# A mixture-of-experts layer on one core: expert blocks of 512 rows instead of 256, with the up-projections first, then the next rows' transposes, then the down-projection tile by tile

## The chip, the cores and the metric

The kernel runs on one core of a Trainium2 chip. The metric is the time of one execution on the device, in microseconds (us). Engines are named as in the profile: PE is TensorE's matmul side (PEld its weight loads), DVE is VectorE, ACT is ScalarE, POOL is GpSimd and SP is SyncE, which here only issues transfers.

## The reference

For 8 batches of 512 tokens of width 256, an attention layer without softmax is followed by a layer of 8 experts, of which every token takes two:

```python
x = x + ga * attention(layernorm(x) * (1 + ca) + sa)
h = layernorm(x) * (1 + cb) + sb
logits = h @ gate_w.T                       # 8 experts, the two best per token, weights wte
for e in range(8):
    t = silu(h @ w1[e].T) * (h @ w3[e].T)   # 256 -> 1024, twice: the up-projections
    out = out + wte[:, e:e + 1] * (t @ w2[e].T)   # 1024 -> 256: the down-projection
x = x + gb * out
```

## The kernel before, in words

The first part (attention, layer norms, routing; up to about 230 us of the span) writes each token's row twice into a table `xg` in HBM, in the region of each of its two experts. The change leaves this part's code as it is. Behind each region's rows, rows of padding are written (`pad`), one block long.

The second part goes through the experts and, inside an expert, through its rows in blocks of `BLK` = 256 rows (two tiles of 128), with one block of 128 rows (`tail_block`) where an odd tile is left. Each engine runs its own loop; semaphores tie them together. In a block `g`:

- SP loads the rows of block g + 1 into `rows` once block g's have been transposed (`load_rows`).
- PE transposes rows into `ps7` (`turn`), ACT copies them to `xhi` and DVE writes the rest, `xlo` (`turned`). All matrices are kept as a high and a low part, so that each product is three matmuls: high by high, and the two cross terms.
- For each of the 8 slices `f` of the hidden width, `up(g, f)` issues 12 matmuls (two projections, three products, two halves of the inner dimension) with `BLK` moving columns. ACT takes the silu of one half (`sg`), DVE multiplies with the other (`hf`), ACT copies to `hhi` (`high`), and DVE writes `hlo` (`low`).
- `down(g, f)` issues three matmuls for each of the two row tiles, with a piece of `hhi` or `hlo` as the stationary matrix and 256 columns of weights moving. Before the change `down` runs `LAG` = 3 slices behind `up`, and the next block's transposes (`turn(g + 1)`) stand ahead of the last `up`.
- DVE scales the result (`gated`), and POOL adds the rows into `out` by an indirect transfer for each tile (`finish`) and gathers the gate rows of the next block (`gates`).

During the first block of an expert, ACT and DVE also split the next expert's weights from `raw` into `whi` and `wlo` (`high_weights`, `low_weights`), in 8 chunks, and ACT's queue refills `raw`. The two experts of a pair use the weight buffers 0 and 1 in turn. The number of blocks of each expert comes from a small table `tab` that DVE computes from the counts; every engine reads it at run time.

In the profiled execution 32 blocks of 256 rows and 3 of 128 rows run: each expert has four blocks, and the second, fourth and seventh have a 128-row block behind them. This is the stretch of the trace from 234.56 us to 846 us.

Of the kernel before, what the change touches and what calls it, by code (L numbers as in the profile page):

```python
# [16 lines left out]
P = 128  # L17
# [5 lines left out]
BLK = 256  # L23
# [6 lines left out]
LAG = 3  # L30
# [61 lines left out]
def blocks_of(v):  # L92


    full = ((v >> 1) & 31).with_bounds(min_val=1, max_val=B * S // BLK)
    return full, v & 1, v >> 6


def experts(eng, tab, expert):


    def pair(e, last):
        v = [eng.value_load(tab[0:1, bass.ds(e + half, 1)], min_val=2, max_val=64 * 64 - 1) for half in range(2)]
        for half in range(2):
            expert(e + half, half, not (last and half), *blocks_of(v[half]))

    with eng.Fori(0, E // 2 - 1) as m:
        pair(m * 2, False)
    pair(E - 2, True)


def adaln_moe_kernel(nc, x, modc_in, modb_in, attp, cst, we, out):
    _, CW = constants()
    ctx = ExitStack()
    with ctx:
# [10 lines left out]
        xg = nc.dram_tensor("xg", [E * CAP, RW], F32, kind="Internal").ap()  # L126
# [96 lines left out]
        hf = sb("hf", [P, NF, BLK])  # L223
# [101 lines left out]
        def _(sp):  # L325
# [75 lines left out]
            def expert(e, half, more, full, tail, g0):  # L401
# [4 lines left out]
                n = full + tail  # L406
                if more:
                    pad(sp, e + 1)
                with sp.If(n > 1):
                    with sp.Fori(1, n) as k:  # L410
                        load_rows(e * CAP + k * BLK, g0 + k)
                if more:
                    hold(sp, pad_st, e * 16 + 32)
                    load_rows((e + 1) * CAP, g0 + n)
                else:
                    load_rows(0, g0 + n)
                    hold(sp, row_ld, (g0 + n) * 16 + 16)
                    hold(sp, add_st, (g0 + n) * 32)
# [5 lines left out]
        def _(pe):  # L424
# [132 lines left out]
            def expert(e, half, more, full, tail, g0):  # L557
                hi, lo = whi[half], wlo[half]
                hold(pe, wp_l, (e + 1) * NCH)

                def up(g, f):

                    pe.wait_ge(hf_r, g * NF + f + 1)
                    for n_, o in enumerate((0, BLK)):
# [24 lines left out]
                def hidden(g, c_, n):  # L589

                    pe.wait_ge(hf_r, g * NF + c_ * NTF + NTF + 4)
                    for j in range(NTF):
                        mm = pe.transpose(ps[2 * c_][:, j * P:(j + 1) * P],
                                          hf[:, 2 * c_ + j // NT, j % NT * P:(j % NT + 1) * P], ident)
                    mm.then_inc(gu_ps, n)

                def tail_block(g):
# [4 lines left out]
                    pe.wait_ge(hf_r, g * NF + 4)  # L602
                    for c_ in range(2):
                        for n_ in range(2):
# [7 lines left out]
                            if c_ == 1 and n_ == 0:  # L612
                                hidden(g, 0, 1)
                    turn(g + 1)
                    for f in range(NF):
# [4 lines left out]
                        if f == 0:  # L620
                            pe.wait_ge(y_r, g + 1)
# [7 lines left out]
                with pe.Fori(0, full) as k_:  # L629
                    g = g0 + k_  # L630
                    pe.wait_ge(xh_r, g + 1)
                    for f in range(NF):
                        if f == NF - 1:
                            turn(g + 1)
                        up(g, f)
                        if f >= LAG:
                            down(g, f - LAG)
                    for f in range(NF - LAG, NF):
                        down(g, f)
                with pe.If(tail > 0):  # L640
                    tail_block(g0 + full)
# [8 lines left out]
        def _(act):  # L650
# [106 lines left out]
            def expert(e, half, more, full, tail, g0):  # L757

                def high(g, f):
                    act.wait_ge(hf_r, g * NF + f + 1 + 4)  # L760
                    act.activation(hhi[:, f, :], hf[:, f, :], ACT.Copy).then_inc(hi_r, 1)  # L761
# [7 lines left out]
                def block_(g, first):  # L769
                    for f in range(NF):  # L770
# [3 lines left out]
                        act.activation(sg[:, f % 2, :], ps[f % 4][:, 0:BLK], ACT.Silu).then_inc(sg_r, 1)  # L774
                        if first and more and f < NCH - 1:
                            if f == 0:
                                hold(act, raw_ld, (e + 2) * (16 * NCH))
                            high_weights(1 - half, f)
                            if f:
                                refill(f - 1)  # L780
                    turned(g + 1)
                    high(g, NF - 1)
                    if first and more:
                        high_weights(1 - half, NCH - 1)
                        refill(NCH - 2)
                        refill(NCH - 1)

                def tail_block(g):


                    def gate(c_, n, m):
                        act.wait_ge(gu_ps, g * NF + n)
                        act.activation(hf[:, NTF + 2 * c_:NTF + 2 * c_ + 2, :].rearrange("p a b -> p (a b)"), ps[2 * c_][:, :],
                                       ACT.Silu).then_inc(sg_r, m)
# [11 lines left out]

                block_(g0, True)
                with act.If(full > 1):
                    with act.Fori(1, full) as k:
                        block_(g0 + k, False)  # L810
                with act.If(tail > 0):
                    tail_block(g0 + full)
# [5 lines left out]
        def _(dve):  # L818
# [241 lines left out]
            tlink(dve.tensor_scalar(tabf[:, 1, :], tabf[:, 2, :], float(NT - 1), None, ALU.add))  # L1060
            tlink(dve.tensor_copy(tabi[:, :], tabf[:, 1, :]))
            tlink(dve.tensor_scalar(tab[:, 0:E], tabi[:, :], NT.bit_length() - 1, None, ALU.logical_shift_right))
            tlink(dve.tensor_copy(tabf[:, 3, :], tab[:, 0:E]))
            tlink(dve.tensor_tensor_scan(tabf[:, 0, :], c("ones")[:, 0:E], tabf[:, 3, :], 0.0, ALU.mult, ALU.add))
            tlink(dve.tensor_tensor(tabf[:, 1, :], tabf[:, 0, :], tabf[:, 3, :], ALU.subtract))
            dve.scalar_tensor_tensor(tab[:, 0:E], tabf[:, 1, :], 64.0, tabf[:, 2, :], ALU.mult, ALU.add).then_inc(tab_r, 1)
# [5 lines left out]
            def turned(g):  # L1072

                dve.wait_ge(xh_r, g + 1)
                dve.tensor_tensor(xlo[:, :, :].rearrange("p k n -> p (k n)"), ps[7][:, :],
                                  xhi[:, :, :].rearrange("p k n -> p (k n)").bitcast(F32), ALU.subtract).then_inc(xT_r, 1)
# [3 lines left out]
            def expert(e, half, more, full, tail, g0):  # L1080

                def low(g, f):
                    dve.wait_ge(hi_r, g * NF + f + 1)
                    dve.tensor_tensor(hlo[:, f, :], hf[:, f, :], hhi[:, f, :].bitcast(F32), ALU.subtract)\  # L1084
                       .then_inc(hs_r, 1)

                def block_(g, first):
                    for f in range(NF):
# [3 lines left out]
                        dve.tensor_tensor(hf[:, f, :], ps[f % 4][:, BLK:2 * BLK], sg[:, f % 2, :], ALU.mult)\  # L1092
                           .then_inc(hf_r, 1)
                        if first and more and f < NCH - 1:
                            low_weights(1 - half, f, (e + 1) * NCH + f + 1).then_inc(wp_l, 1)
                    low(g, NF - 1)
                    turned(g + 1)
                    if first and more:
                        low_weights(1 - half, NCH - 1, (e + 2) * NCH).then_inc(wp_l, 1)
                    gated(g, NT)  # L1100

                def gated(g, tiles):

                    dve.wait_ge(gb_ld, g * 32 + 32)
# [205 lines left out]
```

## Time and profile before

| | us |
|---|---|
| median of 3 runs | 856.75 (855.09 to 856.92) |
| the profiled execution, its own time | 860.55 |
| its span in the profile | 858.9 |
| PE busy in the span | 795.0 (93%) |
| DVE busy | 487.0 (57%) |
| ACT busy | 364.2 (42%) |
| POOL busy | 329.4 (38%) |

The profiled execution took 860.55 us, of which 858.9 lie in the span, so a difference in the span is a difference in the time. It is 3.8 us above the median of the runs. Since PE is busy 93% of the span, what counts is how densely PE works, and where it waits.

### The profile page before, as it was taken

Reading aid. Unit: us, or ns where it says so; the run is one execution under the profiler, and the core shown is the slowest. Engines: PE = TensorE matmul, PEld = TensorE weight load, DVE = VectorE, ACT = ScalarE, POOL = GpSimd, SP = SyncE. Lnnn points to the kernel's source line nnn. Section 1 sums busy time; section 2 is a strip of 40 time slices with the busy share of each in tenths; the row PEclk is TensorE's granted clock in tenths of the full one; section 3 lists DMA queues with packets and bytes.
Section 4 is the critical chain, followed back from the end, with each engine's and each line's share of the span. In section 5 each row is a group of like instructions: output and inputs, shape, how many; then the busy total and the mean of one; then the engine's idle time right before and its main releaser. Section 6 shows DMA issues by size and latency. Waiting matters only on the chain.

```text
span 858.9 us, 18025 instructions
## 1 busy us (share of the span) xinstructions
PE 795.0 (93%) x5944; PEld 739.3 (86%) x5945; DVE 487.0 (57%) x1350; ACT 364.2 (42%) x782; POOL 329.4 (38%) x357
## 2 busy tenths in 40 slices
PE   5999999985479999999999999999999999999993
PEld 3867777754379999998999999899999999999993
DVE  4667777767755456445545744564474465444442
ACT  3444444524344355335434534454363354433441
POOL 1222555546632343225224432532344222343441
PEclk9999999996589999999999999999999999999997
DMA  9501222232663236224522722462263212232231
GB/s 354 190 2 44 95 93 93 94 114 93 225 195 76 50 69 178 42 58 105 135 61 38 193 49 49 83 169 49 50 184 53 57 35 49 38 51 49 38 54 19
DMA packets 42915, 78.87 MB, mean 92 GB/s; under 512 B 6770, under 2 KB 26810, under 8 KB 42626
## 3 DMA queue, kind: packets, MB, share of 16 engines
q0 software_dynamic: 17664, 26.66, 16.5%
q1 hardware_dynamic: 18308, 32.97, 12.0%
q10 hardware_dynamic: 6912, 18.88, 7.3%
q8 instruction: 13, 0.21, 0.1%
q14 instruction: 18, 0.15, 0.1%
HBM read 54.96 MB, written 24.31 MB: 92 GB/s over the span
## 4 chain that ended last, share of the span: by engine, by line
PE 80%; DVE 6%; issue 4%; ACT 2%; POOL 2%; DMA 1%; DVEq 0%; SPq 0%; ACTq 0%; POOLq 0%
PE ps L570 42%; PE ps L583 21%; PE ps L528 4%; PE ps L511 3%; PE ps L608 2%; PE ps L553 2%; POOL xg L1182 2%; PE ps L526 1%; DVE st L830 1%; PE ps L477 1%; ACT xn L658 1%; PE ps L459 1%; PE ps L624 1%; DMA xg<-kv,slot_last 1%; DMA rows<-xg 1%
## 5 line engine op out<-in xcount | busy, mean ns | idle before, releaser
L570 PE MATMUL ps<-xhi,whi 128*128 128x256 f32 x1024 | 211.0, 288 | 9.1 <-issue 9.1
L570 PE MATMUL ps<-xlo,whi 128*128 128x256 f32 x1024 | 206.3, 283 | 0.0
L570 PE MATMUL ps<-xhi,wlo 128*128 128x256 f32 x1024 | 205.7, 282 | 0.0
L774 ACT ACTIVATE sg<-ps 128x256 f32<-128x256 f32 x256 | 98.4, 384 | 235.1 <-PE ps L570 225.6
L1092 DVE TENSOR_TENSOR hf<-ps,sg 128x256 f32<-128x256 f32 x256 | 108.5, 424 | 146.7 <-ACT sg L774 138.9
L570 PEld LDWEIGHTS ps<-xhi,whi 128*128 128x128 f32 x1024 | 158.5, 191 | 10.9 <-issue 10.7
L1084 DVE TENSOR_TENSOR hlo<-hf,hhi 128x256 fp32r<-128x256 f32 x256 | 108.6, 424 | 100.2 <-ACT hhi L761 100.2
L570 PEld LDWEIGHTS ps<-xlo,whi 128*128 128x128 f32 x1024 | 158.6, 190 | 0.0
L570 PEld LDWEIGHTS ps<-xhi,wlo 128*128 128x128 f32 x1024 | 158.5, 191 | 0.0
L761 ACT ACTIVATE hhi<-hf 128x256 fp32r<-128x256 f32 x256 | 106.8, 417 | 89.5 <-DVE hf L1092 88.5
L583 PE MATMUL ps<-whi,hlo 128*128 128x256 f32 x512 | 144.7, 283 | 0.0
L583 PE MATMUL ps<-whi,hhi 128*128 128x256 f32 x512 | 144.2, 282 | 0.0
L583 PE MATMUL ps<-wlo,hhi 128*128 128x256 f32 x512 | 143.6, 280 | 0.0
L1241 POOL DMA_INDIRECT out<-ysb,rowid x70 | 116.1, 1659 | 22.4 <-issue 21.5
L1236 POOL COPY rowid<-meta 128x2 int32<-128x2 int32 x35 | 6.5, 185 | 307.6 <-DVE ysb L1107 307.6
L583 PEld LDWEIGHTS ps<-wlo,hhi 128*128 128x128 f32 x512 | 96.8, 189 | 0.0
L583 PEld LDWEIGHTS ps<-whi,hhi 128*128 128x128 f32 x512 | 96.8, 189 | 0.0
L583 PEld LDWEIGHTS ps<-whi,hlo 128*128 128x128 f32 x512 | 96.7, 189 | 0.0
L1228 POOL DMA_INDIRECT gbr<-gbscr,meta x70 | 72.0, 1028 | 25.4 <-issue 21.0
L1182 POOL DMA_INDIRECT xg<-h,slot x56 | 57.1, 1019 | 53.0 <-DVE h L962 35.8
L969 DVE TENSOR_TENSOR wlo<-raw,whi 128x768 fp32r<-128x768 f32 x64 | 60.9, 956 | 7.4 <-ACT whi L672 7.2
L672 ACT ACTIVATE whi<-raw 128x768 fp32r<-128x768 f32 x64 | 53.1, 836 | 0.0
(181 smaller groups left out, 933.1 us busy)
## 6 DMA issues: line engine op xcount, KB each, us to landing
raw<-we ACTq DMA_DIRECT2D x48, 384.0 KB
rows<-xg SPq DMA_DIRECT2D x36, 256.0 KB, 2.8
raw<-we SPq DMA_DIRECT2D x16, 384.0 KB
out<-X SPq DMA_DIRECT2D x8, 512.0 KB, 4.4
modb<-modscr SPq DMA_DIRECT2D x8, 384.0 KB, 3.9
X<-x SPq DMA_DIRECT2D x1, 2560.0 KB, 18.5
xg<-padt SPq DMA_DIRECT2D x8, 266.0 KB, 3.2
X<-x SPq DMA_DIRECT2D x3, 512.0 KB, 11.9
```

Source lines behind the costliest of these rows:

```text
L528: mm = pe.matmul(o, gT[:, k, j * P:(j + 1) * P], owg[:, k, :], start=False, stop=(k == KH - 1))
L570: mm = pe.matmul(ps[f % 4][:, o:o + BLK], a[:, at:at + P], b_[:, k, :], start=(k == 0 and a is hi and b_ is xhi), stop=(k == KH - 1 and b_ ...
L583: mm = pe.matmul(ps[4 + t][:, 0:D], a[:, f, t * P:(t + 1) * P], b_[:, at:at + D], start=(f == 0 and a is hhi and b_ is hi), stop=(f == NF ...
L672: act.activation(whi[dst][:, bass.ds(chunk * WC, WC)], raw[:, bass.ds(chunk * WC, WC)], ACT.Copy)\
L761: act.activation(hhi[:, f, :], hf[:, f, :], ACT.Copy).then_inc(hi_r, 1)
L774: act.activation(sg[:, f % 2, :], ps[f % 4][:, 0:BLK], ACT.Silu).then_inc(sg_r, 1)
L969: return dve.tensor_tensor(wlo[dst][:, bass.ds(chunk * WC, WC)], raw[:, bass.ds(chunk * WC, WC)], whi[dst][:, bass.ds(chunk * WC, WC)].bit ...
L1084: dve.tensor_tensor(hlo[:, f, :], hf[:, f, :], hhi[:, f, :].bitcast(F32), ALU.subtract)\
L1092: dve.tensor_tensor(hf[:, f, :], ps[f % 4][:, BLK:2 * BLK], sg[:, f % 2, :], ALU.mult)\
L1182: pool.indirect_dma_start(xg, bass.IndirectOffsetOnAxis(ap=slots(b, q)[:, n:n + 1], axis=0), routed_rows(b, q)[:, n % NJ, :], None)\
L1228: pool.indirect_dma_start(gbr[:, t, :], None, gbscr, bass.IndirectOffsetOnAxis(ap=meta[:, t, E + 1:E + 2].bitcast(I32), axis=0))\
L1241: pool.indirect_dma_start(out, bass.IndirectOffsetOnAxis(ap=rowid[:, t:t + 1], axis=0), ysb[:, t, :], None, bounds_check=B * S - 1, oob_is ...
```

## The change

The block becomes 512 rows (four tiles). All eight `up` of a block are issued first, with 512 moving columns and two pairs of PSUM banks in turn instead of four shared banks. Then PE waits until the block before has been scaled, and transposes the next block's rows into `ps6` and `ps7` (8 transposes instead of 4). Then comes the down-projection, tile by tile: tiles 0 and 1 (accumulated in `ps4` and `ps5`), a wait until the transposed rows have left `ps6` and `ps7`, and tiles 2 and 3 in those banks. DVE scales and POOL adds each tile when it is done. The splitting of the next expert's weights is spread over every second slice and the end of the first block. What is left of an expert's rows after the blocks of 512 goes through up to three 128-row blocks. Loads of rows, of their metadata and the padding are 512 rows long.

```diff
-BLK = 256
+BLK = 512
 def turn(g):
                 pe.wait_ge(row_ld, g * 16 + 16)
                 for k in range(KH):
                     for t in range(NT):
-                        mm = pe.transpose(ps[7][:, k * BLK + t * P:k * BLK + (t + 1) * P], rows[:, t, k * P:(k + 1) * P],
-                                          ident)
+                        mm = pe.transpose(ps[6 + k][:, t * P:(t + 1) * P], rows[:, t, k * P:(k + 1) * P], ident)
 def up(g, f):
-                                mm = pe.matmul(ps[f % 4][:, o:o + BLK], a[:, at:at + P], b_[:, k, :],
+                                mm = pe.matmul(ps[f % 2 * 2 + n_][:, :], a[:, at:at + P], b_[:, k, :],
-                def down(g, f):
-                    pe.wait_ge(hs_r, g * NF + f + 1)
-                    if f == 0:
-                        pe.wait_ge(y_r, g + 1)
-                    at = (2 * KH * F) + f * D
-                    for t in range(NT):
+                def down(g, t, fs):
+                    for f in fs:
+                        if t == 0:
+                            pe.wait_ge(hs_r, g * NF + f + 1)
+                        at = (2 * KH * F) + f * D
...
                     for f in range(NF):
-                        if f == NF - 1:
-                            turn(g + 1)
                         up(g, f)
-                        if f >= LAG:
-                            down(g, f - LAG)
-                    for f in range(NF - LAG, NF):
-                        down(g, f)
+                    pe.wait_ge(y_r, t0 + k_ * NT + 1)
+                    turn(g + 1)
+                    for t in range(2):
+                        down(g, t, range(NF - 1))
+                    for t in range(2):
+                        down(g, t, range(NF - 1, NF))
+                    pe.wait_ge(xT_r, g + 2)
+                    for t in range(2, NT):
+                        down(g, t, range(NF))
                 with pe.If(tail > 0):
-                    tail_block(g0 + full)
+                    with pe.Fori(0, tail) as k_:
+                        tail_block(g0 + full + k_, t0 + full * NT + k_)
...
 # ACT
             def turned(g):
                 act.wait_ge(tp_ps, g + 2)
-                act.activation(xhi[:, :, :].rearrange("p k n -> p (k n)"), ps[7][:, :], ACT.Copy).then_inc(xh_r, 1)
+                for k in range(KH):
+                    ins = act.activation(xhi[:, k, :], ps[6 + k][:, :], ACT.Copy)
+                ins.then_inc(xh_r, 1)
...
-                        if first and more and f < NCH - 1:
+                        if first and more and f % 2:
+                            prepare(f // 2)
+                    high(g, NF - 1)
                     turned(g + 1)
-                    high(g, NF - 1)
 # DVE
             def turned(g):
                 dve.wait_ge(xh_r, g + 1)
+                for k in range(KH):
+                    ins = dve.tensor_tensor(xlo[:, k, :], ps[6 + k][:, :], xhi[:, k, :].bitcast(F32), ALU.subtract)
+                ins.then_inc(xT_r, 1)
...
                     low(g, NF - 1)
                     turned(g + 1)
-                    gated(g, NT)
+                    for t in range(NT):
+                        if first and more:
+                            prepare(NF // 2 + t)
+                        gated(g, t, t0 + t, NT)
 # POOL
+            def finish(g, n, tiles, following, next_tiles):
                 pool.tensor_copy(rowid[:, :], meta[:, :, E:E + 1].bitcast(I32).rearrange("p t o -> p (t o)")).then_inc(id_r, 1)
                 hold(pool, id_r, g + 1)
-                if following is not None:
-                    weights_of(following)
-                for t in range(NT):
+                for t in range(tiles):
+                    hold(pool, y_r, n + t + 2)
+                    if t == tiles - 1 and following is not None:
+                        weights_of(following)
```

DVE's chain that computes `tab` loses one small operation and gains three.

The order of the instructions shows the change best on PE, at the end of a block. Before, this is PE from the last slices of a 256-row block to its end (L570 is `up`, L583 `down`, L553 the transposes; four more groups of three L583 follow):

```order
L570 MATMUL ps<-xlo,whi 128x256 x2
L583 MATMUL ps<-whi,hhi 128x256
L583 MATMUL ps<-whi,hlo 128x256
L583 MATMUL ps<-wlo,hhi 128x256
L583 MATMUL ps<-whi,hhi 128x256
L583 MATMUL ps<-whi,hlo 128x256
L583 MATMUL ps<-wlo,hhi 128x256
L550 ISA
L553 MATMUL ps<-C,rows 128x128 x4
L563 REGISTER_ALU
L570 MATMUL ps<-xhi,whi 128x256 x2
```

Now the same place of a 512-row block (L572 is `up`, L584 `down`, L556 the transposes, L633 the wait for the scaled block before, L553 that for the loaded rows):

```order
L572 MATMUL ps<-xhi,wlo 128x512 x2
L572 MATMUL ps<-xlo,whi 128x512 x2
L633 ISA
L553 ISA
L556 MATMUL ps<-C,rows 128x128 x8
L584 MATMUL ps<-whi,hhi 128x256
L584 MATMUL ps<-whi,hlo 128x256
L584 MATMUL ps<-wlo,hhi 128x256
```

The transposes have moved from ahead of the last `up` to behind it, and all 96 matmuls of the down-projection stand behind the transposes.

On DVE, before, this is the end of an expert's first block (L1092 writes `hf`, L1084 `hlo`, L1075 `xlo`, L969 `wlo`, L1107 scales):

```order
L1092 TENSOR_TENSOR hf<-ps,sg 128x256
L1084 TENSOR_TENSOR hlo<-hf,hhi 128x256
L1074 REGISTER_ALU
L1075 TENSOR_TENSOR xlo<-ps,xhi 128x512
L968 ISA
L969 TENSOR_TENSOR wlo<-raw,whi 128x768
L1104 ISA
L1107 REGISTER_ALU
L1107 SCALAR_TENSOR_TENSOR ysb<-ps,meta,gbr 128x256
```

Now, from the last slice's product on (L1109 writes `hf`, L1098 `hlo`, L1089 `xlo`, L979 `wlo`, L1126 scales; three more pairs of L979 and L1126 follow):

```order
L1109 TENSOR_TENSOR hf<-ps,sg 128x512
L978 REGISTER_ALU
L979 TENSOR_TENSOR wlo<-raw,whi 128x768
L1098 TENSOR_TENSOR hlo<-hf,hhi 128x512
L1087 REGISTER_ALU
L1089 TENSOR_TENSOR xlo<-ps,xhi 128x512 x2
L978 REGISTER_ALU
L979 TENSOR_TENSOR wlo<-raw,whi 128x768
L1123 ISA
```

A chunk of the next weights now stands between the last product and the last `hlo`, and `xlo` takes two operations.

## Rows read from the trace of the kernel before

**Rows 1.** The page: granted clock in 40 slices, chain by engine

```profile
PEclk9999999996589999999999999999999999999997
PE 80%; DVE 6%; issue 4%; ACT 2%; POOL 2%; DMA 1%; DVEq 0%; SPq 0%; ACTq 0%; POOLq 0%
```

**Rows 2.** The chain that ended last, start us, us: second and third expert

```profile
349.71 5.74 PE ps L570 x48
356.18 1.43 PE ps L570 x12
364.46 2.84 PE ps L583 x24
...
405.87 1.40 PE ps L570 x12
414.76 5.69 PE ps L570 x48
```

**Rows 3.** The timeline of ACT, start us, us: `turned`, once in each block

```profile
347.19 0.59 ACT L751 ACTIVATE xhi<-ps 128x512 fp32r<-128x512 f32 x1
382.36 0.59 ACT L751 ACTIVATE xhi<-ps 128x512 fp32r<-128x512 f32 x1
412.25 0.59 ACT L751 ACTIVATE xhi<-ps 128x512 fp32r<-128x512 f32 x1
447.13 0.59 ACT L751 ACTIVATE xhi<-ps 128x512 fp32r<-128x512 f32 x1
```

**Rows 4.** Matmuls of 512 columns: two pieces of the chain, two of PE's timeline

```profile
22.29 5.46 PE ps L511 x24
167.34 2.76 PE ps L477 x12
...
386.09 0.63 PE L608 MATMUL ps<-whi,xlo 128*128 128x512 f32 x2
388.42 0.62 PE L608 MATMUL ps<-wlo,xhi 128*128 128x512 f32 x2
```

**Rows 5.** PE's timeline: the transposes for the first and the second block

```profile
229.59 1.09 PE L553 MATMUL ps<-C,rows 128*128 128x128 f32 x4 [3.16 <-DMA rows<-xg]
234.56 0.79 PE L570 MATMUL ps<-xhi,whi 128*128 128x256 f32 x2 [3.89 <-issue]
254.17 1.11 PE L553 MATMUL ps<-C,rows 128*128 128x128 f32 x4 [4.66 <-DMA rows<-xg]
```

**Rows 6.** SP's timeline, then the chain, up to the second block's start

```profile
224.39 0.38 SPq L380 DMA_DIRECT2D rows<-xg  x1
...
248.46 5.67 DMA rows<-xg
255.28 2.56 PE ps L570 x12
257.85 3.64 PE ps L583 x24
```

**Rows 7.** Timelines of PE, ACT and DVE in the 128-row block

```profile
394.40 0.39 PE L624 MATMUL ps<-whi,hhi 128*128 128x256 f32 x1 [0.47 <-DVE hlo L1121]
...
391.83 0.60 ACT L751 ACTIVATE xhi<-ps 128x512 fp32r<-128x512 f32 x1 [1.12 <-PE ps L553]
...
392.46 0.69 DVE L1075 TENSOR_TENSOR xlo<-ps,xhi 128x512 fp32r<-128x512 f32 x1 [0.31 <-ACT xhi L751]
393.66 0.69 DVE L1121 TENSOR_TENSOR hlo<-ps,hhi 128x512 fp32r<-128x512 f32 x1 [0.51 <-ACT hhi L798]
```

**Rows 8.** The chain between the sixth and the seventh expert

```profile
691.00 1.90 issue
692.89 7.42 PE ps L570 x48
```

**Rows 9.** Timelines of DVE and POOL after the last matmul

```profile
846.10 0.88 DVE L1107 SCALAR_TENSOR_TENSOR ysb<-ps,meta,gbr 128x256 f32<-128x256 f32 x2 [0.56 <-PE ps L583]
...
850.17 1.58 POOL L1241 DMA_INDIRECT out<-ysb,rowid  x1 [0.30 <-issue]
```

More of the change, by code:

```diff
@@ L29 @@
 RAT = 3
-LAG = 3
 CAP = B * S + BLK
@@ L92, in blocks_of @@
 def blocks_of(v):
-    full = ((v >> 1) & 31).with_bounds(min_val=1, max_val=B * S // BLK)
-    return full, v & 1, v >> 6
+    again = ((v >> 2) & 15).with_bounds(min_val=0, max_val=B * S // BLK - 1)
+    return again, v & (NT - 1), (v >> 6) & 127, v >> 13
 def experts(eng, tab, expert):
     def pair(e, last):
-        v = [eng.value_load(tab[0:1, bass.ds(e + half, 1)], min_val=2, max_val=64 * 64 - 1) for half in range(2)]
+        v = [eng.value_load(tab[0:1, bass.ds(e + half, 1)], min_val=0, max_val=128 * 128 * 64 - 1) for half in range(2)]
         for half in range(2):
@@ L125, in adaln_moe_kernel @@
         gbscr = nc.dram_tensor("gbscr", [B, D], F32, kind="Internal").ap()
[L126 removed]
+        xg = nc.dram_tensor("xg", [E * CAP + BLK, RW], F32, kind="Internal").ap()
         C = sb("C", [P, sum(n for _, n in CW.values())])
@@ L399, in _, with expert @@
             sp.wait_ge(tab_r, 1)
-            def expert(e, half, more, full, tail, g0):
+            def expert(e, half, more, again, tail, g0, t0):
                 for s in scat_end:
@@ L552, in turn, with expert @@
                     for t in range(NT):
-                        mm = pe.transpose(ps[7][:, k * BLK + t * P:k * BLK + (t + 1) * P], rows[:, t, k * P:(k + 1) * P],
-                                          ident)
+                        mm = pe.transpose(ps[6 + k][:, t * P:(t + 1) * P], rows[:, t, k * P:(k + 1) * P], ident)
                 mm.then_inc(tp_ps, 1)
-            def expert(e, half, more, full, tail, g0):
-                hi, lo = whi[half], wlo[half]
+            def expert(e, half, more, again, tail, g0, t0):
+                hi, lo, full = whi[half], wlo[half], again + 1
                 hold(pe, wp_l, (e + 1) * NCH)
@@ L563, in up @@
                     pe.wait_ge(hf_r, g * NF + f + 1)
-                    for n_, o in enumerate((0, BLK)):
+                    for n_ in range(2):
                         for a, b_ in ((hi, xhi), (lo, xhi), (hi, xlo)):
@@ L755, in _, with expert, prepare @@
             act.wait_ge(x1_st, 16 * B)
-            def expert(e, half, more, full, tail, g0):
+            def expert(e, half, more, again, tail, g0, t0):
                 def high(g, f):
-                    act.wait_ge(hf_r, g * NF + f + 1 + 4)
-                    act.activation(hhi[:, f, :], hf[:, f, :], ACT.Copy).then_inc(hi_r, 1)
+                    act.wait_ge(hf_r, g * NF + f + 1 + 2)
+                    act.activation(hhi[:, f, :], hf[:, f % 2, :], ACT.Copy).then_inc(hi_r, 1)
+                def prepare(n):
+                    if n == 0:
+                        hold(act, raw_ld, (e + 2) * (16 * NCH))
+                    high_weights(1 - half, n)
+                    if n:
+                        refill(n - 1)
                 def refill(n):
@@ L805, in tail_block @@
                     high_half(1, NF)
+                full = again + 1
                 block_(g0, True)
-                with act.If(full > 1):
+                with act.If(again > 0):
                     with act.Fori(1, full) as k:
@@ L811, in expert @@
                 with act.If(tail > 0):
-                    tail_block(g0 + full)
+                    with act.Fori(0, tail) as k:
+                        tail_block(g0 + full + k)
             experts(act, tab, expert)
@@ L1074, in turned, with expert, prepare, block_ @@
                 dve.wait_ge(xh_r, g + 1)
-                dve.tensor_tensor(xlo[:, :, :].rearrange("p k n -> p (k n)"), ps[7][:, :],
-                                  xhi[:, :, :].rearrange("p k n -> p (k n)").bitcast(F32), ALU.subtract).then_inc(xT_r, 1)
+                for k in range(KH):
+                    ins = dve.tensor_tensor(xlo[:, k, :], ps[6 + k][:, :], xhi[:, k, :].bitcast(F32), ALU.subtract)
+                ins.then_inc(xT_r, 1)
             turned(0)
-            def expert(e, half, more, full, tail, g0):
+            def expert(e, half, more, again, tail, g0, t0):
                 def low(g, f):
                     dve.wait_ge(hi_r, g * NF + f + 1)
-                    dve.tensor_tensor(hlo[:, f, :], hf[:, f, :], hhi[:, f, :].bitcast(F32), ALU.subtract)\
+                    dve.tensor_tensor(hlo[:, f, :], hf[:, f % 2, :], hhi[:, f, :].bitcast(F32), ALU.subtract)\
                        .then_inc(hs_r, 1)
-                def block_(g, first):
+                def prepare(n):
+                    low_weights(1 - half, n, (e + 1) * NCH + n + 1).then_inc(wp_l, 1)
+                def block_(g, t0, first):
                     for f in range(NF):
@@ L1128, in tail_block @@
                     low_half(1)
-                    gated(g, 1)
-                block_(g0, True)
-                with dve.If(full > 1):
+                    gated(g, 0, n_, 1)
+                full = again + 1
+                block_(g0, t0, True)
+                with dve.If(again > 0):
                     with dve.Fori(1, full) as k:
-                        block_(g0 + k, False)
+                        block_(g0 + k, t0 + k * NT, False)
                 with dve.If(tail > 0):
-                    tail_block(g0 + full)
+                    with dve.Fori(0, tail) as k:
+                        tail_block(g0 + full + k, t0 + full * NT + k)
             experts(dve, tab, expert)
```

119 lines of the change are left out of this document (59 added, 60 removed).

## The prediction

> **What bounds the kernel now.** I read the page first. PE carries 80% of the chain that ended last, and its granted clock is full everywhere but around slices 10 to 12 (about 200 to 260 us) and at the very end [rows 1]. So the second part is a stream of matmuls, and three things count: the time from one matmul to the next, PE's few waits, and what lies behind the last matmul. The chain in order of time gives the first. In the second expert 48 matmuls of `up` take 5.74 us, 12 take 1.43, and 24 of `down` 2.84; in the third expert 48 of `up` take 5.69 and 12 take 1.40 [rows 2]. That is 117 to 120 ns for 256 columns. ACT's `turned` comes once in a block, so its distances are block times: two blocks take 35.17 us in the second expert and 34.88 in the third [rows 3]. Nearly all of it is matmuls: of 17.58 us for one block, 96 of `up` take 5.74 + 4 x 1.43 = 11.46, 48 of `down` 2 x 2.84 = 5.68, and 0.44 is left for the four transposes and their seams. PE's longest wait in this part is 4.66 us ahead of the second block's transposes, for rows whose transfer began at 248.46 us and took 5.67 [rows 5, 6].
>
> **The change, part by part.**
>
> *Blocks.* Every expert has four blocks of 256 now, so it gets two of 512 with nothing over; the three blocks of 128 rows stay three. That makes 16 blocks of 512. Products and columns stay the same.
>
> *Wider `up`.* 192 matmuls of 256 columns (two blocks) become 96 of 512. Two blocks' `up` take 22.92 us in the second expert (11.46 twice) and 2 x (5.69 + 4 x 1.40) = 22.58 in the third, mean 22.75. The trace has no 512-column `up`, but it has others of that width: 5.46/24 = 227 ns, 2.76/12 = 230 ns, and in the 128-row block 10 in 2.33 us (386.09 to 388.42), 233 ns [rows 4]. I take the middle one, which is also nearest in kind (L477: weights stationary, activations moving). 96 x 0.230 = 22.08 saves 0.67 us; 227 would save 0.96, 233 0.38. The gain is small because the columns pass at about 2.2 per ns at either width. There are as many transposes as before, with one seam fewer, about 0.1 us. Together 0.77 us a block, 16 blocks: **-12.3** (between -7.7 and -17).
>
> *Moved transposes, and the wait for `xlo`.* Call the end of the last `up` T. PE transposes until about T + 0.9. Tiles 0 and 1 take 48 x 0.118 = 5.7 us, to T + 6.6, and only then must `xlo` be done. The chain, with a 512-column operation at 0.6 us on ACT and 0.69 on DVE [rows 7]: silu to T + 0.65; product to T + 1.4; in an expert's first block a weight chunk on ACT, then `high`, to T + 2.6; two copies to `xhi`, T + 3.9; two `xlo`, T + 5.3. That leaves 1.3 us in a first block and, without the chunk, some 2.3 us in a second. The last `hlo`, at about T + 3.3, is wanted after 42 matmuls, at T + 5.9. Inside the `up` phase a pair of banks is needed again one `up` (2.76 us) after it was filled and is free after 1.4. So this term is **0**, hidden under `down`; where a chain outruns its cover, each us costs up to 16. POOL's four adds at 1.6 us and four gathers fit into a block of 34 us, and the wait for the scaled block before (L633) was met some 20 us earlier. All transposes and `down` are queued behind it.
>
> *The first blocks.* The second block's rows are now wanted after eight wide `up` (22.1 us, and about 2 more at the lower clock), near 259 us. From 248.46 that gives them 10.5 us, against 5.67 for half the bytes; twice that, 11.3, is the worst. The wait of 4.66 goes. Behind it the clock was at its lower level: 12 `up` took 2.56 us instead of 1.40, 24 `down` 3.64 instead of 2.84 [rows 6], and the transposes some 0.4 more: 2.4 us that go too. **-7.1** (-4 if the rows come late).
>
> The first block's start moves the other way. Its rows were asked for at 224.39 us [rows 6] and PE transposed at 229.59; then it stood 3.89 us until 234.56, for the table and its branches [rows 5]. The second 256 KB take 0.8 to 5.2 us more. With the middle of that, eight slow transposes and a second copy still fit almost into the present 3.89 us. Two more small operations in the table's chain cost 0.4. **+0.8** (0.4 to 4).
>
> *The 128-row blocks.* Here the transposes' chain is on the path: `xhi` begins at 391.83, `xlo` at 392.46, the second `hlo` ends at 394.35, and PE waits for it until 394.40 [rows 7]. Now: four more transposes, begin of `xhi` 392.18; two copies, 393.38; two `xlo`, 394.76; `hlo`, 395.45. PE goes on at 395.5, 1.1 us later. Three blocks: **+3.3**. PE's stall there grows from 0.47 to 1.2 us. After a stall of 1.90 the clock was low for a while, and 48 `up` took 7.42 instead of 5.7 us [rows 8]; after 0.47 it stayed. If 1.2 us is enough, it is 3 x 1.7 = 5 us more.
>
> *The end.* After the last matmul DVE scales two tiles (0.88 us), and POOL issues two adds of 1.6, the second at 850.17 [rows 9]. Of this, one tile's scaling and one add remain; the add would start near 847.6. **-2.6**.
>
> Sum: -12.3 - 7.1 + 0.8 + 3.3 - 2.6 = -17.9 us on 858.9 in the profile. The same difference from the runs' median of 856.75 gives 839.
>
> **The rivals.**
>
> 1. *A chain outruns its cover (slower).* The place is the wait for `xlo` before tile 2, in every block. For it: between T and that wait ACT and DVE have ten long operations in a first block, on two engines that wait for each other. Against it: 1.3 and 2.3 us of slack by measured durations. It decides once the chain takes 2.9 us longer than worked out, since 8 x (2.9 - 1.3) + 8 x (2.9 - 2.3) = 17.6. At 4 us longer the stalls are 35 us, and the time 874.
> 2. *The wide matmul passes one column per clock.* At the lower clock level 12 matmuls of 256 columns took 2.56 us, 213 ns each, which is one column per clock at 1.2 GHz [rows 6]. At 2.4 GHz 512 columns would take 213 ns as well, a block's `up` 20.5 us, and the term would be 16 x (22.75 - 20.5 + 0.1) = -38 instead of -12.3: 813. Against it stand three kinds of 512-column matmuls at 227 to 233 ns [rows 4]. The Trainium skill ("TensorE: Matmul & The Clock Gate", "Back-to-back issue gap") gives columns over 2.4 GHz plus about 2.5 ns, 216 ns for 512 columns, which would put this case at 817. By that rule 256 columns would take 109 ns, and the trace does not agree, with 117 to 120.
> 3. *The width brings nothing.* With 237 ns for 512 columns, twice the present pace, that term is only the seams, -1.6, and the time 850.
> 4. *The edges give nothing.* The first block's rows 4 us late, part of the wait left in the second block (3 us), and the lower clock after each stall in the 128-row blocks (5 us): 839 + 3 + 3 + 5 = 850.
>
> **How the numbers follow.** Main case 0.66, with 832 to 845 as its own range; rival 1 0.06, rival 2 0.06, rival 3 0.11, rival 4 0.11. The range 832 to 850 leaves out rivals 1 and 2 and a little at its edges. A measurement of this kernel can tell about 0.2% (1.7 us). Of the cases only the first rival can be slower, and near its deciding point it would be no change: faster 0.92, same 0.02, slower 0.06.
>
> **What would show it.** In the profile after: `up` every 230 ns; 34.2 us from one `turned` to the next instead of 35.0 for two; no wait for loaded rows near 250 us and no second dip of the clock; PE without a wait at the first matmul of tile 2; about 1.2 us of stall for `hlo` in the 128-row block; one add behind the last scaling. The prediction is wrong if PE waits for `xlo` or `hf` in each block, if `up` comes every 216 or 237 ns, or if the first `up` starts after 237 us.

## The result and the profile after

The changed kernel takes 842.82 us (median of 4 runs, 841.42 to 843.87) against 855.99 of the kernel before (4 runs, 855.09 to 856.92): ratio 0.9845, interval 0.9825 to 0.9865. That is 13.2 us less, where 17.9 were forecast; 839 was predicted and 832 to 850 given as the range. In the profiled executions the span falls from 858.9 to 841.0 us, by exactly the 17.9 of the sum, but the terms are not those of the sum, and the profiled execution of before lies 3.8 us above the median of the three runs known when the prediction was made.

The page of the changed kernel, the lines that answer to [rows 1], with its costliest `up` group:

```profile
PEclk9999999997589999999999999999999999999998
PE 81%; DVE 7%; issue 4%; ACT 3%; DMA 1%; POOL 1%; DVEq 0%; ACTq 0%; SPq 0%; POOLq 0%
...
L572 PE MATMUL ps<-xhi,whi 128*128 128x512 f32 x512 | 161.9, 397 | 6.7 <-issue 6.7
```

PE still carries the chain. The 512 matmuls of a group take the place of 1024 of 256 columns [rows 2 has their pace].

The chain in order of time (start us, us), changed kernel, three stretches: the first expert, the end of the second with its 128-row block, and the sixth to the seventh expert (answers to [rows 2, 6, 8]):

```profile
235.99 24.02 PE ps L572 x96
260.00 0.87 PE ps L556 x8
260.88 11.40 PE ps L584 x96
272.27 22.39 PE ps L572 x96
...
341.51 22.41 PE ps L572 x96
363.92 0.87 PE ps L556 x8
364.79 11.31 PE ps L584 x96
376.10 4.13 PE ps L608 x18
...
389.19 22.66 PE ps L572 x96
...
679.58 1.10 issue
680.68 22.66 PE ps L572 x96
```

Read three things here. Away from the first block `up` takes 22.4 us for 96 matmuls, 233 ns each, and 22.66 only where PE stood 1.1 to 1.5 us ahead of it (third, fifth and seventh expert). The second block's transposes (260.00) follow the first block's `up` without a wait, and no dip of the clock comes after them: 96 matmuls take 22.39 from 272.27 on. And one block follows the other without a gap. What PE waited for from 225 us on:

```profile
PE ps L572 <- issue: 6.7, 4, 2.7
PE ps L556 <- DMA rows<-xg: 4.7, 1, 4.7
PE ps L623 <- DVE hlo L1137: 3.7, 3, 1.2
```

The 4.7 us for rows are the first block's, not the second's. L623 is `down` of the 128-row block.

ACT's timeline, where `turned` comes once in a block (answers to [rows 3]), and DVE's in the 128-row block (to [rows 7]):

```profile
296.59 1.07 ACT L755 ACTIVATE xhi<-ps 128x512 fp32r<-128x512 f32 x2
331.26 1.06 ACT L755 ACTIVATE xhi<-ps 128x512 fp32r<-128x512 f32 x2
365.85 1.06 ACT L755 ACTIVATE xhi<-ps 128x512 fp32r<-128x512 f32 x2
```

```profile
384.09 1.29 DVE L1089 TENSOR_TENSOR xlo<-ps,xhi 128x512 fp32r<-128x512 f32 x2 [1.23 <-ACT xhi L755]
385.29 0.68 DVE L1137 TENSOR_TENSOR hlo<-ps,hhi 128x512 fp32r<-128x512 f32 x1
```

From one `turned` to the next it is 34.67 us across the seam from the first to the second expert (by the chain 34.66 for a block in the first, 272.27 to 306.93) and 34.59 us in the second; 34.2 were forecast. In the 128-row block the two `xlo` now stand right ahead of the second `hlo`, and PE waits for that one.

A ledger from the chain, by the first `up` of an expert (before 234.56, 314.20, 397.14, 467.38, 550.08, 620.35, 692.89, 775.39; after 235.99, 306.93, 389.19, 458.77, 540.93, 610.41, 680.68, 761.96):

| stretch | before | after | difference |
|---|---|---|---|
| start to the first `up` | 234.56 | 235.99 | +1.4 |
| first expert | 79.64 | 70.94 | -8.7 |
| third, fifth, eighth expert to its last matmul | 211.1 | 208.2 | -2.9 |
| second, fourth, seventh (with a 128-row block) | 248.14 | 245.70 | -2.4 |
| sixth expert and the gap behind it | 72.54 | 70.27 | -2.3 |
| behind the last matmul | 12.9 | 9.9 | -3.0 |

### The profile page after: what moved, and what is told of

It is laid out like the page before. It is cut to its first block, busy times and chain, and to the rows that moved or that the text cites. A ratio compares the mean times of both kernels' runs of the same rounds, so it can differ in the third digit from the quotient of the medians.

```text
span 841.0 us, 13821 instructions
## 1 busy us (share of the span) xinstructions
PE 783.8 (93%) x4424; PEld 659.2 (78%) x4425; DVE 456.1 (54%) x1100; ACT 323.4 (38%) x530; POOL 302.9 (36%) x318
## 3 DMA queue, kind: packets, MB, share of 16 engines
q1 hardware_dynamic: 21124, 36.20, 13.2%
## 4 chain that ended last, share of the span: by engine, by line
PE 81%; DVE 7%; issue 4%; ACT 3%; DMA 1%; POOL 1%; DVEq 0%; ACTq 0%; SPq 0%; POOLq 0%
PE ps L572 43%; PE ps L584 21%; PE ps L531 4%; PE ps L514 3%; PE ps L556 2%; PE ps L608 2%; PE ps L529 1%; DVE st L840 1%; PE ps L480 1%; ACT xn L661 1%; PE ps L462 1%; DMA rows<-xg 1%; DVE stc L901 1%; PE ps L523 1%; ACT gT L733 1%
## 5 line engine op out<-in xcount | busy, mean ns | idle before, releaser
L572 PE MATMUL ps<-xhi,whi 128*128 128x512 f32 x512 | 161.9, 397 | 6.7 <-issue 6.7
L787 ACT ACTIVATE sg<-ps 128x512 f32<-128x512 f32 x128 | 76.5, 598 | 224.8 <-PE ps L572 224.8
L572 PE MATMUL ps<-xhi,wlo 128*128 128x512 f32 x512 | 161.4, 396 | 0.0
L572 PE MATMUL ps<-xlo,whi 128*128 128x512 f32 x512 | 161.1, 395 | 0.0
L1109 DVE TENSOR_TENSOR hf<-ps,sg 128x512 f32<-128x512 f32 x128 | 88.5, 691 | 129.1 <-ACT sg L787 129.1
L584 PE MATMUL ps<-whi,hhi 128*128 128x256 f32 x512 | 144.6, 282 | 0.0
L584 PE MATMUL ps<-wlo,hhi 128*128 128x256 f32 x512 | 143.6, 280 | 0.0
L584 PE MATMUL ps<-whi,hlo 128*128 128x256 f32 x512 | 143.3, 280 | 0.0
L1098 DVE TENSOR_TENSOR hlo<-hf,hhi 128x512 fp32r<-128x512 f32 x128 | 88.5, 692 | 69.8 <-ACT hhi L766 69.8
L572 PEld LDWEIGHTS ps<-xhi,whi 128*128 128x128 f32 x512 | 95.4, 189 | 29.4 <-issue 7.7
L572 PEld LDWEIGHTS ps<-xlo,whi 128*128 128x128 f32 x512 | 96.4, 188 | 23.7
L572 PEld LDWEIGHTS ps<-xhi,wlo 128*128 128x128 f32 x512 | 96.4, 188 | 23.5
L766 ACT ACTIVATE hhi<-hf 128x512 fp32r<-128x512 f32 x128 | 80.9, 632 | 76.4 <-DVE hf L1109 75.7
L584 PEld LDWEIGHTS ps<-whi,hlo 128*128 128x128 f32 x512 | 96.5, 188 | 0.0
L584 PEld LDWEIGHTS ps<-wlo,hhi 128*128 128x128 f32 x512 | 96.3, 188 | 0.0
L584 PEld LDWEIGHTS ps<-whi,hhi 128*128 128x128 f32 x512 | 96.2, 188 | 0.0
L1126 DVE SCALAR_TENSOR_TENSOR ysb<-ps,meta,gbr 128x256 f32<-128x256 f32 x67 | 31.5, 482 | 87.1 <-PE ps L584 81.6
L979 DVE TENSOR_TENSOR wlo<-raw,whi 128x768 fp32r<-128x768 f32 x64 | 60.7, 954 | 1.2
## 6 DMA issues: line engine op xcount, KB each, us to landing
X<-x SPq DMA_DIRECT2D x1, 2560.0 KB, 17.9
```

The source lines that it names most:

```text
L572: mm = pe.matmul(ps[f % 2 * 2 + n_][:, :], a[:, at:at + P], b_[:, k, :], start=(k == 0 and a is hi and b_ is xhi), stop=(k == KH - 1 and b ...
L584: mm = pe.matmul(ps[4 + t][:, 0:D], a[:, f, t * P:(t + 1) * P], b_[:, at:at + D], start=(f == 0 and a is hhi and b_ is hi), stop=(f == NF ...
L766: act.activation(hhi[:, f, :], hf[:, f % 2, :], ACT.Copy).then_inc(hi_r, 1)
L787: act.activation(sg[:, f % 2, :], ps[f % 2 * 2][:, :], ACT.Silu).then_inc(sg_r, 1)
L979: return dve.tensor_tensor(wlo[dst][:, bass.ds(chunk * WC, WC)], raw[:, bass.ds(chunk * WC, WC)], whi[dst][:, bass.ds(chunk * WC, WC)].bit ...
L1098: dve.tensor_tensor(hlo[:, f, :], hf[:, f % 2, :], hhi[:, f, :].bitcast(F32), ALU.subtract)\
```

## The experiments

**The kernel before, profiled once more.** No edit. Expected:

> The kernel before, unchanged, profiled once more. The changed kernel's profile is 17.9 us below the first profile of before, but the medians of the runs are 13.2 us apart. Theory A: the first profile of before held something that its other runs do not, the stall of 1.90 us between the sixth and the seventh expert with the lower clock behind it (3.2 us together, a seventh expert of 82.5 us against 82.8 but a sixth of 72.5 against 70.3). Then this profile has all experts without a 128-row block at 70.3 us and a span near 855. Rival: the stall belongs to the program and stands here too, span near 859.

Measured: 861.0 us, span 859.3. Its chain:

```profile
691.55 1.90 issue
693.45 7.44 PE ps L570 x48
```

Theory A fell: the gap of 1.90 us between the sixth and seventh expert belongs to the program; this profile has it again, with the lower clock behind it. The gap is 1.10 us in the changed kernel and 0.84 to 1.14 in its variants, and behind it the clock stays: 96 `up` take 22.66 us in the changed kernel. The lower clock does not always follow: in the profile of the variant with late refills (below), the same 1.90 us gap stands ahead of 48 matmuls in 5.92 us. So the dips of the clock are one part of the spread between executions. For the kernel before these reach from 855.1 to 861.0 us, and the mean granted clock recorded with them goes the other way: 0.971 in executions of 855.6 to 856.0 us, 0.963 to 0.965 in all above 859.2. Both profiled executions, 860.55 and 861.0, are at the slow end (0.965 and 0.963).

**The width alone, taken away.**

```diff
-mm = pe.matmul(ps[f % 2 * 2 + n_][:, :], a[:, at:at + P], b_[:, k, :],
+for c_ in (0, 256):    # outside of the loop over the three products
+    mm = pe.matmul(ps[f % 2 * 2 + n_][:, c_:c_ + 256], a[:, at:at + P], b_[:, k, c_:c_ + 256],
```

> The changed kernel with each up matmul of 512 columns split into two of 256, all else as in the changed kernel (same blocks, order, tiles). Theory: the matmul passes about 2.2 columns per ns at either width, so the width brings almost nothing: 96 pairs take 22.6 to 22.9 us against 22.40, 16 blocks add 3 to 8 us, time 845 to 850. Rival: the width brought the whole steady gain and more, because the new order would cost something by itself: more than 10 us, above 853.

Measured: 846.62 us (4 runs, 844.29 to 847.88), ratio to before 0.9865 (0.9839 to 0.989), inside the expected 845 to 850; the changed kernel had 842.82 (0.9845), and the next variant, which was run beside this one and keeps the changed kernel's pace, 842.69. So about 4 us of the 13 hang on the width of the matmuls, with a spread of 3.6 us between this variant's four runs. The chain shows that their pace is not one number (second, third, third and fourth expert):

```profile
344.16 21.78 PE ps L573 x192
391.09 23.29 PE ps L573 x192
...
426.65 23.04 PE ps L573 x192
...
461.83 22.62 PE ps L573 x192
```

In the second and the eighth expert 192 narrow matmuls took 21.8 us, less than 96 wide ones (22.4); in the fourth and sixth 22.6; in the first (but for its first block), third, fifth and seventh, which read the first weight buffer, 23.0 to 23.3. The second and the fourth expert run the same instructions, at 21.8 and 22.6 us. "The columns pass at about 2.2 per ns at either width" is a mean over such cases, not a limit. Why one stretch has 113 ns and another 121 stays open.

**Another order of the banks.**

```diff
-for n_ in range(2):
-    for a, b_ in ((hi, xhi), (lo, xhi), (hi, xlo)):
-        for k in range(KH):
+for a, b_ in ((hi, xhi), (lo, xhi), (hi, xlo)):
+    for k in range(KH):
+        for n_ in range(2):
```

> The changed kernel with the up matmuls of a slice in another order: consecutive matmuls write the two banks of a slice in turn (gate, up, gate, up) and each bank is accumulated in every second matmul. The measured pace of the 512-column up is 233 ns, where 213 would be one column per clock. Theory 1: the 20 ns come from the operands (4 bytes wide) or from the weight load and have nothing to do with the bank: 233 ns again, time 843. Theory 2: six accumulations in a row into one bank cost them: 216 to 225 ns, 16 x 96 x 10 to 17 ns = 15 to 26 us less, 817 to 828.

Measured: 842.69 us (0.9826, 0.9807 to 0.9846), and 22.41 us for 96 `up` again. Theory 2 fell: six accumulations in a row into one bank cost nothing.

**The operands' width.** The `up` matmuls read tiles of zeros in bfloat16, so the expert products are left out; every other operation and wait stays, and POOL once fills the tiles of zeros.

```diff
-mm = pe.matmul(ps[f % 2 * 2 + n_][:, :], a[:, at:at + P], b_[:, k, :],
+mm = pe.matmul(ps[f % 2 * 2 + n_][:, :], wz[:, f * P:(f + 1) * P], xz[:, k, :],
```

> The changed kernel with the 1536 up matmuls on 2-byte operands (tiles of zeros in bfloat16, same shapes, banks and counts; the expert products are left out by this, all other work and every wait stays). Theory 1: what holds the 512-column matmul at 233 ns is the 4-byte operand; with 2 bytes it goes to the 216 ns of the Trainium skill's rule, 96 in 20.7 us, 16 x 1.65 = 26 us less: span near 815. Theory 2: it is something that does not depend on the operands' width (the stream of weight load and matmul, the bank): 233 ns again, span near 841.

Measured: 816.61 us, span 815.0, 26.0 below the changed kernel's span. A piece of its chain and two groups of its page:

```profile
272.51 20.74 PE ps L576 x96
```

```profile
L576 PE MATMUL ps<-zz 128*128 128x512 bf16 x1536 | 336.7, 381 | 6.4 <-issue 6.4
L576 PEld LDWEIGHTS ps<-zz 128*128 128x128 bf16 x1536 | 149.6, 98 | 187.2 <-issue 10.6
```

216 ns a matmul, the pace of the Trainium skill's rule ("TensorE: Matmul & The Clock Gate", "Back-to-back issue gap"). The trace agrees with the rule here for 2-byte operands (20.74/96 = 216 ns, one execution); the 4-byte ones take 17 ns more at 512 columns. A weight load is 98 ns long here and 189 in the changed kernel, but at 512 columns both fit under the matmul. Which of the two operands costs the 17 ns stays open, and so does any part that the zeros or their fixed place may have.

**The order alone.** Blocks of 256 rows in the new order (the first lines of the edit):

```diff
-BLK = 512
+BLK = 256
-again = ((v >> 2) & 15).with_bounds(min_val=0, max_val=B * S // BLK - 1)
+again = ((v >> 1) & 31).with_bounds(min_val=0, max_val=B * S // BLK - 1)
```

> The new order alone: blocks of 256 rows as before (192 matmuls of 256 columns for 512 rows, two tiles, at most one 128-row block behind them), but first all up, then the transposes, then the down-projection tile by tile, with the changed kernel's banks. Theory: the order by itself is worth nothing in the steady part (17.5 us a block), and the wait for the second block's rows stays, since they are wanted at about 249 us and land near 252: 853 to 857, as before. Rival: the order brings the gain (no wait near 250 us, shorter seams), 845 or less.

Measured: 858.32 us (10 runs), ratio 1.0005 (0.9991 to 1.0019): no change, as expected, but for other reasons. The wait for the second block's rows had gone, and something else had come. The chain:

```profile
249.58 0.44 PE ps L556 x4
...
256.81 0.90 DVE wlo L979
...
258.68 0.39 ACT sg L787
...
268.68 5.68 PE ps L584 x48
274.36 11.21 PE ps L572 x96
285.57 0.44 PE ps L556 x4
...
357.33 0.44 PE ps L556 x4
...
374.85 0.44 PE ps L556 x4
```

and what PE waited for:

```profile
PE ps L572 <- DVE hf L1109: 6.2, 6, 1.1
```

An undisturbed block takes 17.33 us in the first expert (268.24 to 285.57, transposes to transposes) and 17.52 in the second (357.33 to 374.85), but the stretch from 249.58 to 268.24 takes 18.66: behind an expert's first block PE waits for `hf`, because DVE is still splitting weights. `up` of a first block also takes more, in the second expert 11.95 (309.01 to 320.96) instead of 11.39. That is some 1.9 us for each of the seven experts with splitting, 13 in all, more than the 7.1 of stall and dip near 250 us. Since this profile's span (856.1) is still 2.8 us below before's, the new order must gain some 9 us elsewhere; these were not followed one by one.

**The order alone, with the splitting spread over two blocks.**

```diff
-if first and more and f % 2:
-    prepare(f // 2)
+if first and more and f % 2:          # first is 1 or 2, for an expert's first two blocks
+    prepare((first - 1) * 4 + f // 2)
...
-            prepare(NF // 2 + t)      # DVE; the four chunks at the block's end, ACT's likewise
```

> The new order with blocks of 256 rows once more, but the splitting of the next expert's weights spread over an expert's first two blocks: four chunks in each, at every second slice, none at a block's end. With all eight chunks in one 256-row block PE waited for hf (6.2 us in six waits) and stood at the seam behind it, and an expert's first block took 18.66 + 0.7 us instead of 17.33. Theory: what 512 rows bought is room for this splitting (DVE needs some 16 us of work in a first block of 17.3 us, 22 in one of 34.6); with it spread out each expert loses its 2.0 us, seven experts make 14 us, time 843 to 847, near the kernel with 512 rows. Rival: the loss comes with the order itself and stays, 855 or more.

Measured: 857.87 us (10 runs), ratio 1.0006 (0.999 to 1.0022), where 843 to 847 were expected. My theory fell in its consequence: the loss at the seam is gone, but the time is not back. The chain of the second expert, and behind it a line of PE's timeline in the third:

```profile
306.07 5.69 PE ps L572 x48
311.79 3.11 PE ps L572 x24
314.91 3.12 PE ps L572 x24
...
324.16 5.69 PE ps L572 x48
329.87 3.11 PE ps L572 x24
332.99 3.11 PE ps L572 x24
342.23 11.39 PE ps L572 x96
```

```profile
395.01 0.50 PE L572 MATMUL ps<-xhi,whi 128*128 128x256 f32 x2 [2.45 <-DVE hf L1108]
```

Where weights are split, 24 `up` (two slices) take 3.11 us instead of 2.85, in two blocks now instead of one. With 0.5 us a block in two blocks of seven experts that is some 7 of the 14 us that I wanted back. A slice of 256 columns lasts 1.4 us, and with two pairs of banks its silu, product and a chunk (0.84 on ACT, 0.95 on DVE) must fit beside it; that this is the cause is argued from the durations. At 512 columns a slice lasts 2.8 us, and `up` of a first block with splitting is 22.40 us in the second, fourth and sixth expert, the same as of a block without. Behind two 128-row blocks PE also waited for `hf`, 3.5 us together, which was not followed up; after the longer one, of 2.45 us, the granted clock was full. So 512 rows are what makes the new order affordable, and they do it inside the `up` phase too, not only at its end.

**The kernel before, with late refills.**

```diff
 high_weights(1 - half, f)
-if f:
-    refill(f - 1)
...
 high_weights(1 - half, NCH - 1)
-refill(NCH - 2)
-refill(NCH - 1)
+for n in range(NCH):
+    refill(n)
```

> The kernel before with one thing moved: ACT's queue issues the eight refills of raw (384 KB each) at the end of an expert's first block instead of one behind each slice. Theory: what took the wait for the second block's rows away was not so much that they are wanted later as that they come earlier. The last scatters finished 5.6 us after their issue with four refills beside them, and 2.3 us without. Then the rows' transfer starts near 244 instead of 248.5 and takes under 5 us: the wait of 4.5 us falls to under 1, and the lower clock behind it goes too, 851 to 853. Rival: the refills don't matter, the wait stays at 4 us or more, 857.

Measured: 853.8 us (10 runs), ratio 0.9961 (0.9945 to 0.9978), a little above the expected 851 to 853. Its timeline of PE and then its chain show the mechanism:

```profile
248.62 0.66 PE L553 MATMUL ps<-C,rows 128*128 128x128 f32 x4 [0.40 <-DMA rows<-xg]
```

```profile
239.30 3.56 DMA xg<-kv,slot_last
...
245.51 3.07 DMA rows<-xg
...
248.62 0.66 PE ps L553 x4
249.28 1.41 PE ps L570 x12
```

The wait is 0.40 us instead of 4.66 [rows 5], the rows take 3.07 instead of 5.67 and begin 3 us earlier, because the last scatters finish in 3.56 us, and there is no dip of the clock behind (12 `up` in 1.41, not 2.56 as in [rows 6]). Against the median of before beside it (856.92) this is worth 3.1 us, less than the 7.1 that the profiles show for stall and dip. A likely reason, not shown by a profile, lies in the kernel before: its profiled executions had both dips, 2.4 us here and 1.7 in the seventh expert, and its executions at a granted clock of 0.971 are 4.6 to 5 us faster than the first of them. If those had neither dip, only the stall, 4.3 us shorter now, is left to gain, and at that same clock this variant took 852.0 and 852.7 us, some 3 to 4 less.

**The swap in the 128-row block.**

```diff
 # ACT
-turned(g + 1)
 high_half(1, NF)
+turned(g + 1)
 # DVE
-turned(g + 1)
 low_half(1)
+turned(g + 1)
```

> The changed kernel with two steps swapped in the 128-row block: ACT and DVE make the second half of hhi and hlo before they turn the next rows into xhi and xlo, instead of after. Theory: PE's stall for hlo there (1.2 us, three times) comes from the doubled xhi and xlo ahead of it; it falls to under 0.3 us, and the transposed rows are still ready before the next block's first matmul: 3 us less than the changed kernel, 839 to 841. Rival: the time is given back, since the next block now waits for xhi or xlo: 842 to 844.

> The changed kernel with the swapped steps in the 128-row block, in the same call as the changed kernel. Theory: the whole 0.7 us by which the stall for hlo shrinks in each of three blocks, and not more, so 2 us less than the changed kernel. Rival: nothing beyond the spread of the runs, under 1 us.

> The changed kernel again, beside the next one on the same chip, for the price of the swap in the 128-row block. Expected: 842 to 844 us, 13 to 15 us below the kernel before; the stall for hlo in the 128-row block 1.2 us, three times; no wait near 250 us.

Measured: 840.57 us at first (0.981, 0.979 to 0.9831); once more, 842.02 (0.9809, 0.9789 to 0.9828) beside 843.29 for the changed kernel (0.9831, 0.9815 to 0.9848). PE's wait in the swapped kernel; in the changed kernel beside it the row reads 3.7, 3, 1.2 as before:

```profile
PE ps L623 <- DVE hlo L1137: 1.5, 3, 0.5
```

The stall falls to 0.5 us each time, not to the under 0.3 of the first expectation, so by 2.2 us in sum, as the second had it, and the median by 1.3; the intervals overlap, so the gain in time is likely but not shown. Of the versions that do all the work it is the fastest.

**All adds at the block's end.**

```diff
-hold(pool, y_r, n + t + 2)
+hold(pool, y_r, n + tiles + 1)
```

> The changed kernel, but POOL starts a block's adds into the output only when all tiles of the block are scaled, as the kernel before did. Theory: the tile by tile adds matter only behind the last matmul; the four adds then stand one behind another at 1.9 us each, of which now only the last remains, so the end grows by 4 to 6 us: 847 to 849, with the blocks' pace unchanged. Rival: the end is set by the landing of the last transfer and nothing shows, 843.

Measured: 849.78 us (0.9913, 0.9887 to 0.9938), 7 us above the changed kernel, about 1 more than the expected 4 to 6. The changed kernel's timeline of POOL and, behind it, the chain of this variant:

```profile
830.36 1.54 POOL L1259 DMA_INDIRECT out<-ysb,rowid  x1 [0.30 <-issue]
832.50 1.54 POOL L1259 DMA_INDIRECT out<-ysb,rowid  x1 [0.60 <-issue]
```

```profile
833.15 0.50 DVE ysb L1126
...
834.58 0.46 POOL out L1259
836.51 1.55 POOL out L1259
...
840.21 1.54 POOL out L1259
```

The last add starts 7.1 us behind the start of the last scaling (833.15), against 1.3 in the changed kernel (831.16 to 832.50). The variant's first `up` also began at 237.03, 1 us later than in the changed kernel's profile, which is about what exceeds the expectation. Adding tile by tile is needed with four tiles: at a block's end their adds cost more than the change's whole end term.

## Why the prediction was right, and where its terms were not

- **The pace of `up` (-12.3 forecast).** This is the step that failed in size. I took 230 ns from the matmul nearest in kind and got 233, at the upper end of my three rows; 22.40 instead of 22.08 us for 96, sixteen times, is 5.1 us. Two blocks took 34.88 or 35.17 us [rows 3] and one takes 34.67 or 34.59 now, so the term is 8 x 0.21 + 8 x 0.58 = 6.3 us, just under the lower bound of 7.7. It lies nearer to rival 3's -1.6 than to mine. How it divides between order and width stays open. By the blocks of 256 rows in the new order (twice 17.33 = 34.66 us where the first weight buffer is read, twice 17.52 = 35.04 where the second is) the width gives nothing with the first buffer and 0.45 us a block with the second. By the split matmuls it gives 0.6 with the first and with the second 0.2 or -0.6. Both come to about 4 us in all.
- **The rule of 216 ns (rival 2)** was rightly set low for these operands: 233 to 236 ns in 15 of 16 blocks. With 2-byte operands (zeros) the case shows 216, worth 26 us.
- **The chain under `down` (0 forecast; rival 1).** Right. `xlo` was done at 264.32 in the first block and 298.98 in the second, and tile 2 was due near 266.6 and 301.3, so the slack was 2.3 us in both, where I had 1.3 for a first block: ACT's chunk (260.53 to 261.37) ran beside DVE's product (260.67 to 261.36), which I had put one behind the other. Inside the `up` phase I had counted only silu and product, 1.4 us of 2.76, and not the chunk beside them; at 512 columns there is room for it, at 256 there is not.
- **The first blocks (-7.1 forecast).** The first expert lost 8.7 us. Some 0.4 of it are its two blocks' share of the pace, so the term measured 8.3 in the profile, with the 0.55 us in which PE stood ahead of the second expert before. The reason given, that the rows are wanted later, is half of it: the scatters finished 2.3 us after their last issue instead of 5.6, because the refills of `raw` had moved away from them. The late refills alone cut the wait to 0.40 us in the kernel before. Moving the prefetch was an edit that I had costed at nothing.
- **The start (+0.8 forecast)** was +1.4: the rows took 6.55 us, and PE transposed at 231.32.
- **The 128-row blocks (+3.3 forecast).** Each is 0.8 to 1.0 us longer (13.09 us from 376.10 to 389.19, against 12.07 from 385.07 to 397.14 in the kernel before), and the stall is 1.2 us as worked out. No dip of the clock followed. The term is +2.8.
- **The end (-2.6 forecast)** was -3.0.
- **Not foreseen: -2.5 between the sixth and the seventh expert,** 0.8 of it the gap (1.90 to 1.10 us) and 1.7 the dip that no longer followed (7.42 us for 48 `up` [rows 8]). The gap belongs to the program; the dip is not in every execution. Without the two dips of the profiled execution of before (2.4 and 1.7 us) the profiles would differ by 13.8 us, close to the 13.2 of the medians; that the faster executions of before lack them is inferred from their times and clocks, not shown. If so, up to 2.4 of the forecast 7.1 for the first blocks are missing from the medians too.
- **Not foreseen either: about -2.0 that is left over,** by the rows mostly at the seams. Before, PE stood 0.37 us ahead of the fourth and sixth expert and about 0.2 ahead of a 128-row block (764.31 to 764.51), and the first 48 `up` of most experts took 5.87 to 6.02 us instead of 5.7; in the changed kernel the next `up` follows at once (295.54 + 11.40 to 306.93). What made the old gaps stays open.

The terms as measured add up, the last as the remainder: -6.3 - 8.3 + 1.4 + 2.8 - 3.0 - 2.5 - 2.0 = -17.9.

So the time came out inside the range with the largest term half as large as forecast, helped by 4.5 us that I had not foreseen. The profile's exact agreement with the sum is chance; without the 4.5 us the time would have been near 847, in the range but above the 845 of my main case.

## What to carry to other kernels

Price a wider matmul by the pace of the same shape and the same operand width, and take the slowest of the nearest rows. When a loop's order or block changes, list what its prefetches stood beside before: here a refill that moved by some microseconds took away a stall that the diff seemed to have nothing to do with. And ask of every phase, not only of its end, whether the other engines' work for one slice fits into PE's time for that slice, since work like the weight splitting decides how small a block may be.

## What the runs showed of the hardware

Three things I had not expected. 512-column matmuls took 216 ns with bfloat16 operands (zeros) and 233 with 4-byte ones, in the same places of the kernel and the same banks. 192 matmuls of 256 columns on 4-byte operands took 21.8 us in the second expert and 22.6 in the fourth, with the same instructions, the clock granted in full and no wait between them. And an idle stretch of 1.90 us was followed by the lower clock level in two profiles (0.53 of full speed over the next 2.1 us, 0.57 over the next 2.6) and not in a third, and one of 2.45 us in a variant was not either.
